# First layer's attention in single-pass parts: projections last in each step, output products scaled and added to x as they come

## The edit

- Every product of the stage but the transposes, the mask and one small bias product runs as three single-pass products of parts: high by high, high by rest, rest by high. ScalarE writes the rounded part of q, k, v, the transposed probabilities and the attended values, VectorE the rest; GpSimd writes the rests of the weights.
- Steps run over all heads without a hardware loop. Two steps make a duo of 256 query rows; the values of a duo are products 256 columns wide (128 for its last block of keys), half of them in each of two steps.
- The exponentials are no longer scaled. The output product of a duo runs in the loop, on rows that still lack the factor 1 / row sum, and one VectorE instruction for each tile multiplies it by that reciprocal and adds it to x. The gate is multiplied into w_o ahead (GpSimd), and the biases of v and of the output are added to x once before the loop, through a product of the v biases with w_o.
- The v projection serves two heads in one group; projection groups and output products share bank W, and the group is last in its step.
- Weights are laid out anew on the host (q, biases, k in one block, v of two heads in another), q's weights are scaled on ScalarE, and w_o is loaded in the first stage into the arena. The scaling and splitting buffers are single or double; the arena of the next stage is loaded when the last part of w_o has been read.
- The norm of the next stage runs tile by tile within the last head's steps.

The diff, additions only (the old bodies that they replace are printed above), cut to its core:

```diff
+    STEPS = HEADS * TILES
+    DUOS = STEPS // 2
+    PER = TILES // 2
     SCALE = float(np.float32(HD) ** np.float32(-0.5))
+    PASSES = ((0, 0), (0, 1), (1, 0))
     x, ht, ps = core.x, core.ht, core.ps
+    chunks = [(causal_blocks(u % TILES) + 3) // 4 for u in range(STEPS)]
+    before = [sum(chunks[:u]) for u in range(STEPS + 1)]
+    PLAN = {0: (0, "k1"), 1: (0, "q1"), 2: (0, "v1"), 3: (1, "k0"), 4: (1, "q0"), 5: (0, "v2"), 6: (0, "v3"),
+            8: (1, "k1"), 9: (1, "q1"), 10: (2, "k0"), 11: (2, "q0"), 14: (2, "v0")}
+    groups = [(0, "k0"), (0, "q0"), (0, "v0")]
...
+        h_part = [core.sb(f"h_part{m}", [P, KT, TOKENS], F32R, ctx) for m in range(2)]
+        qk_part = [[core.sb(f"qk_part{b}{m}", [P, 2, KT, HD], F32R, ctx) for m in range(2)] for b in range(2)]
+        wv_part = [core.sb(f"wv_part{m}", [P, KT, 2 * HD], F32R, ctx) for m in range(2)]
+        wo_part = [[core.sb(f"wo_part{b}{m}", [P, D], F32R, ctx) for m in range(2)] for b in range(2)]
+        q = [[core.sb(f"q{b}{m}", [P, TOKENS], F32R, ctx) for m in range(2)] for b in range(2)]
+        k = [[core.sb(f"k{b}{m}", [P, TOKENS], F32R, ctx) for m in range(2)] for b in range(2)]
+        v = [[core.sb(f"v{b}{m}", [P, TILES, HD], F32R, ctx) for m in range(2)] for b in range(3)]
+        pt = [[core.sb(f"pt{b}{m}", [P, TILES, 2 * P], F32R, ctx) for m in range(2)] for b in range(2)]
+        att = [[core.sb(f"att{b}{m}", [P, 2 * P], F32R, ctx) for m in range(2)] for b in range(2)]
+        wq = [core.sb(f"wq{b}", [P, KT * HD + 2], F32, ctx) for b in range(2)]
...
+        V = ps[:, 6, 0:2 * P]
         W = ps[:, 7, :]
+        def group_bank(n):
+            return T[0] if n == 1 else W
...
+            def bank_free(u, kind, n):
+                at = w_uses.index((u, kind, n))
+                if at > 0:
+                    _, last_kind, last = w_uses[at - 1]
+                    if last_kind == "group":
+                        pe.wait_ge(group_kept, last + 1)
+                    else:
+                        pe.wait_ge(added, 2 * last + 2)
+            def group(u, n):
+                h, what = groups[n]
+                c = int(what[1])
+                bank = group_bank(n)
+                if n != 1:
+                    bank_free(u, "group", n)
+                if what[0] == "v":
+                    pe.wait_ge(wv_rest, h // 2 + 1)
+                    pe.wait_ge(h_rest, c // 2 + 1)
+                    for j in range(2):
+                        t = (2 * c + j) * P
+                        for mh, mw in PASSES:
+                            for kk in range(KT):
+                                last = pe.matmul(bank[:, j * 2 * HD:(j + 1) * 2 * HD], h_part[mh][:, kk, t:t + P],
+                                                 wv_part[mw][:, kk, :], start=(mh + mw + kk == 0),
+                                                 stop=(mh == 1 and kk == KT - 1))
                 else:
+                    pe.wait_ge(qk_rest, h + 1)
+                    pe.wait_ge(h_rest, c + 1)
+                    for mw, mh in PASSES:
+                        for kk in range(KT):
+                            last = pe.matmul(bank, qk_part[h % 2][mw][:, "qk".index(what[0]), kk, :],
+                                             h_part[mh][:, kk, c * BANK:c * BANK + BANK],
+                                             start=(mw + mh + kk == 0), stop=(mw == 1 and kk == KT - 1))
                 last.then_inc(projected, 1)
+            def scores(u):
+                h, i = u // TILES, u % TILES
+                b = h % 2
+                if u >= 2:
+                    pe.wait_ge(exped, u - 1)
+                if i % 4 == 0:
+                    pe.wait_ge(group_kept, number[h, f"q{i // 4}"] + 1)
                 n = causal_blocks(i) * P
+                for mq, mk in PASSES:
+                    for c in range(0, n, BANK):
+                        e = min(n, c + BANK)
+                        pe.matmul(S[u % 2][:, c:e], q[b][mq][:, i * P:i * P + P], k[b][mk][:, c:e],
+                                  start=(mq + mk == 0), stop=(mq == 1 and e < n))
+                pe.matmul(S[u % 2][:, n - P:n], core.ident_bf[:], core.causal_bf[:], start=False,
                           stop=True).then_inc(scored, 1)
+            def turn(u):
+                i = u % TILES
+                pe.wait_ge(exped, u + 1)
+                for c in range(chunks[u]):
+                    at = before[u] + c
+                    if at >= 2:
+                        pe.wait_ge(turned_kept, at - 1)
                     for j in range(4 * c, min(4 * c + 4, causal_blocks(i))):
+                        last = pe.transpose(T[at % 2][:, j % 4 * P:j % 4 * P + P], probs[:, u % 2, j * P:j * P + P],
                                             core.ident[:])
                     last.then_inc(turned, 1)
+            def values(d, half):
+                h, a = d // PER, d % PER
+                if half == 0:
+                    if d == 0:
+                        pe.wait_ge(bo_added, 1)
+                    else:
+                        pe.wait_ge(att_kept, d)
+                    pe.wait_ge(turned_kept, before[2 * d + 1] + 1)
+                    pe.wait_ge(group_kept, v_number(h, a // 2) + 1)
+                else:
+                    pe.wait_ge(turned_kept, before[2 * d + 2])
+                    pe.wait_ge(group_kept, v_number(h, a) + 1)
+                for j in range((a + 1) * half, (a + 1) * (half + 1)):
+                    at = P if j == 2 * a + 1 else 0
+                    for mv, mp in PASSES:
+                        last = pe.matmul(V[:, at:], v[h % 3][mv][:, j, :], pt[d % 2][mp][:, j, at:],
+                                         start=(j + mv + mp == 0), stop=(mv == 1 and j == 2 * a + 1))
+                if half == 1:
+                    last.then_inc(valued, 1)
+            def out(u, d):
+                h = d // PER
+                pe.wait_ge(att_kept, d + 1)
+                pe.wait_ge(wo_rest, h + 1)
+                bank_free(u, "out", d)
+                for j in range(2):
+                    for ma, mw in PASSES:
+                        last = pe.matmul(W[:, j * D:(j + 1) * D], att[d % 2][ma][:, j * P:j * P + P],
+                                         wo_part[h % 2][mw][:], start=(ma + mw == 0), stop=(ma == 1))
                 last.then_inc(outed, 1)
+            def constants(heads):
+                for h in heads:
+                    last = pe.matmul(ps[:, 6, 0:D], bias_v[:, h:h + 1].to_broadcast([P, P]), wo[:, h, :], start=(h == 0), stop=(h == HEADS - 1))
+                return last
+            group(-1, 0)
+            group(-1, 1)
+            scores(0)
+            group(-1, 2)
+            pe.wait_ge(core.wo_in, 16)
+            pe.wait_ge(bias_in, 32)
+            constants(range(HEADS)).then_inc(constant, 1)
+            for u in range(STEPS + 3):
+                if u + 1 < STEPS:
+                    scores(u + 1)
+                if u < STEPS:
+                    turn(u)
+                if u >= 4 and u % 2 == 0:
+                    out(u, (u - 4) // 2)
+                if u >= 2 and u % 2 == 0 and u // 2 - 1 < DUOS:
+                    values(u // 2 - 1, 0)
+                if u >= 3 and u % 2 == 1 and (u - 3) // 2 < DUOS:
+                    values((u - 3) // 2, 1)
+                if u in group_at:
+                    group(u, group_at[u])
+            pe.wait_ge(turned_kept, before[STEPS])
+            for i in range(TILES):
+                norm.turn(pe, i, T)
...
+            def keep_group(n):
+                h, what = groups[n]
+                c = int(what[1])
+                bank = group_bank(n)
                 act.wait_ge(projected, n + 1)
                 if what[0] == "v":
+                    for b in range(2):
+                        last = act.activation(v[(h + b) % 3][0][:, 2 * c:2 * c + 2, :],
+                                              bank.rearrange("p (t b d) -> p b t d", t=2, b=2)[:, b], ACT.Copy)
                 else:
+                    to = (q if what[0] == "q" else k)[h % 2][0]
+                    at = KT * HD + (what[0] == "k")
+                    act.wait_ge(q_scaled, 2 * h + 2)
+                    last = act.activation(to[:, c * BANK:c * BANK + BANK], bank, ACT.Identity, bias=wq[h % 2][:, at:at + 1])
+                last.then_inc(group_high, 1)
...
+            def exps(u):
+                i = u % TILES
+                n = causal_blocks(i) * P
+                act.wait_ge(maxed, u + 1)
+                if u >= 2:
+                    act.wait_ge(turned, before[u - 1])
+                if u >= TILES:
+                    act.wait_ge(inverted, (u - TILES) // 2 + 1)
+                act.activation(probs[:, u % 2, 0:n], S[u % 2][:, 0:n], ACT.Exp, bias=nmax[:, u % 2:u % 2 + 1],
+                               accum_out=rsum[:, i:i + 1]).then_inc(exped, 1)
+            def keep_turned(u):
+                i = u % TILES
+                d = u // 2
+                for c in range(chunks[u]):
```

(203 more changed lines are left out.)

292 lines of the change are left out of this document (85 added, 207 removed).

## What the kernel has to compute

```python
h = _layernorm(x, axis=-1) * (1 + ca) + sa
q = (h @ w_q + b_q).reshape(B_, T_, 16, 128)          # k and v likewise
logits = jnp.einsum('bthd,bThd->bhtT', q, k) * jax.lax.rsqrt(jnp.float32(128))
logits = logits - 10000000000.0 * (1.0 - mask)        # mask: i >= j
weights = jax.nn.softmax(logits, axis=-1)
attn = jnp.einsum('bhtT,bThd->bthd', weights, v).reshape(B_, T_, 16 * 128)
x = x + ga * (attn @ w_o + b_o)                       # ga: a gate per feature
```

## Baseline

| | before |
|---|---|
| time, median of 3 | 1715.42 us (1713.39 to 1715.67) |
| the profiled execution, its own time | 1714.46 us |
| its span in the trace | 1712.8 us |
| TensorE busy | 1466.1 us (86%) |
| VectorE busy | 1026.5 us (60%) |
| ScalarE busy | 537.6 us (31%) |
| GpSimd busy | 221.1 us (13%) |
| mean granted TensorE clock | 0.911 |

### One profiled run, no edit

One profiled execution on the slowest core, in us unless ns is written; L12 is line 12 of the kernel. 1 busy time (PEld: TensorE's weight loads), 2 busy tenths in 40 slices (PEclk: granted clock), 3 DMA queues, 4 the chain that ended last, 5 costly groups with the idle time before them and its releaser, 6 DMA issues. The chain is left out here.

```text
span 1712.8 us, 23749 instructions
## 1 busy us (share of the span) xinstructions
PE 1466.1 (86%) x8010; PEld 1127.1 (66%) x8010; DVE 1026.5 (60%) x2226; ACT 537.6 (31%) x1220; POOL 221.1 (13%) x341
## 2 busy tenths in 40 slices
PE   6999999999999838608999999998989899898026
PEld 4788888888878726404777777776876566685014
DVE  3676666666672431164887878777243478542794
ACT  3333333333320102104444444434021355422401
POOL 1000000000000061362111211112000000000120
PEclk9999999999999775758999999999989999899557
DMA  4000000000000314502000000000210200000000
GB/s 176 13 19 9 9 18 9 18 9 18 0 19 2 145 35 143 199 14 71 22 7 1 28 1 22 0 1 1 93 56 0 83 1 1 13 1 25 0 0 25
DMA packets 17194, 56.10 MB, mean 33 GB/s; under 512 B 3946, under 2 KB 7866, under 8 KB 15968
## 3 DMA queue, kind: packets, MB, share of 16 engines
q1 hardware_dynamic: 10976, 47.96, 8.1%
q0 software_dynamic: 3840, 5.14, 0.9%
q10 hardware_dynamic: 2304, 2.10, 0.4%
HBM read 51.10 MB, written 9.44 MB: 35 GB/s over the span
## 5 line engine op out<-in xcount | busy, mean ns | idle before, releaser
L555 ACT ACTIVATE arena<-acc,nmax 128x128 f32<-128x128 f32 (+7 forms) x128 | 94.8, 741 | 280.0 <-DVE nmax L632 260.0
L477 PE MATMUL acc<-arena,v 128*128 128x128 f32 x1152 | 149.3, 275 | 0.0
L632 DVE TENSOR_REDUCE nmax<-acc 128x1 f32<-128x128 f32 (+7 forms) x128 | 96.8, 756 | 85.7 <-PE acc L456 84.0
L477 PEld LDWEIGHTS acc<-arena,v 128*128 128x128 f32 x1152 | 143.1, 192 | 5.0 <-issue 0.2
L455 PE MATMUL acc<-kt,arena 128*128 128x512 f32 (+3 forms) x384 | 145.2, 487 | 0.0
L180 ACT ACTIVATE ht<-acc,modc 128x128 f32<-128x128 f32 x128 | 49.5, 454 | 276.7 <-PE acc L170 276.2
L1422 PE MATMUL acc<-v,xn 128*128 128x256 f32 x576 | 135.3, 380 | 0.3 <-ACT o L1527 0.3
L1520 ACT ACTIVATE arena<-acc,nmax 128x256 f32<-128x256 f32 (+7 forms) x128 | 94.3, 739 | 109.0 <-DVE nmax L1639 108.5
L1422 PEld LDWEIGHTS acc<-v,xn 128*128 128x128 f32 x576 | 108.3, 190 | 15.8 <-ACT o L1527 0.5
L1392 PE MATMUL acc<-k,wmod 128*128 128x512 f32 (+3 forms) x288 | 109.9, 503 | 4.3 <-ACT arena L1520 2.4
L1639 DVE TENSOR_REDUCE nmax<-acc 128x1 f32<-128x256 f32 (+7 forms) x128 | 95.0, 755 | 29.4 <-PE acc L1393 23.2
(11 more groups left out here) (335 smaller groups left out, 2864.0 us busy)
## 6 DMA issues: line engine op xcount, KB each, us to landing
wexp<-in_l_wexp SPq DMA_DIRECT2D x16, 768.0 KB, 5.3
wmod<-in_wmod SPq DMA_DIRECT2D x4, 1536.0 KB, 7.6
early<-in_l_wqkv SPq DMA_DIRECT2D x14, 385.0 KB, 3.0
wo<-in_l_wo SPq DMA_DIRECT2D x2, 2048.0 KB, 7.9
arena<-in_arena SPq DMA_DIRECT2D x1, 3072.0 KB, 12.8
arena<-in_arena SPq DMA_DIRECT2D x1, 2310.0 KB, 8.6
slots_in<-zero SPq DMA_DIRECT2D x4, 512.0 KB, 13.3
rows<-slots_in ACTq DMA_DIRECT2D x16, 128.0 KB, 2.1
```

Source lines behind the costliest of these rows:

```text
L477: last = pe.matmul(V[:, (i % 4) * P:(i % 4) * P + P], v[b][:, j, :], probs_t[:, s % 2, j, :], start=(j == 0), stop=(j == causal_blocks(i) ...
L555: act.activation(probs[:, s % 2, 0:n], S[s % 2][:, 0:n], ACT.Exp, bias=nmax[:, s % 2:s % 2 + 1], accum_out=rsum[:, s % 2:s % 2 + 1]).then_ ...
L632: dve.tensor_reduce(nmax[:, s % 2:s % 2 + 1], S[s % 2][:, 0:n], AX_X, ALU.max, negate=True).then_inc(maxed, 1)
```

## Timing with the edit

New time over old: 1.0148, so slower.

| | before | after |
|---|---|---|
| time, median | 1715.55 us (4 runs, 1713.39 to 1716.60) | 1740.47 us (4 runs, 1735.33 to 1746.47) |
| ratio to before, 95% interval | | 1.0148 [1.0106, 1.0190] |
| the profiled execution, its own time | 1714.46 us | 1744.70 us |
| its span | 1712.8 us | 1743.1 us |
| TensorE, VectorE, ScalarE busy | 1466.1, 1026.5, 537.6 us | 1443.1, 1035.9, 677.2 us |

The changed kernel is slower by 1.5%. The profile after, in the timeline of TensorE (start us, us, line, operation, idle before), answers to the earlier trace rows: the first transposes of the loop, an output product, the last transposes, the last output product, and the first matmul of the next stage.

What follows compares the result with a forecast made beforehand. The prediction took the first layer's attention to be bound by TensorE. Loop from 46, 507 less 5 for groups done before it, and tail 8 gave 556 instead of 571: 15 us less, 1700 us, range 1660 to 1735.

Steps and rivals of the forecast that it cites:

- TensorE's work in a head: First layer's attention loop: TensorE's work was to stay near 28.5 us a head, with the output products taken in.
- The bank's waits: Bank of projections and outputs: a projection waits for two additions, about 1 us in five of sixteen steps, 2.7 us a head.
- "other" waits: Attention loop: waits elsewhere than behind the output products, put at some 0.5 us a head.
- the values: Value products on TensorE: from 72 instructions to 60 a head, 8.4 to about 7.5 us.
- the scores: Score products on TensorE: from about 8.0 to 6.9 us a head.
- the v projections: Projections of v on TensorE: from 3.7 to 3.0 us a head.
- 3.0 of outputs: Output products, 3.5 us a head in the tail, were to become 24 parts, 3.0 us a head in the loop.
- The loop was to start at 46: Start of the attention loop: from 46 us instead of 43.67; bias product priced at 7 us, splits at about 2.
- The tail: Behind the attention loop: the 59 us there were to shrink to about 8.
- The rival that the prediction named: Attention loop: narrow parts too dear or engines holding each other up, giving 1740 us; slower had chance 0.36.
- The first: TensorE: single-pass parts only 128 wide, 18 a head, cost as much as full precision or more; 1740 us, slower 0.36.
- The second: Loop: three engines, all above 70% busy, hold each other up by 2 to 3 us a head more; 1740 us, slower 0.36.

## Looking back

### Why the prediction was wrong: TensorE's work in a head added up too low, beside a shared PSUM bank

**The cause of the slower kernel.** The predicted time was 15 us less, 1700, with a range up to 1735; the kernel took 1740.47. What made it slower than the one before is the one PSUM bank through which both the projections and the new output products go. With the output products in another bank, at the price of one wait at the scores, the kernel took 1697.16 us, 0.990 of the one before. The shared bank costs 43 us, the rest of the change gains 18, and the sum is the measured 25. About half of the bank's cost is order: with VectorE's additions to x moved ahead of its subtractions of the turned blocks, in the still shared bank, the kernel took 1715.64.

**The bank's waits were foreseen, and nearly at their size.** The prediction said that a projection behind an output product waits for two additions queued behind turned blocks, about 1 us each in five of sixteen steps, which it put at 2.7 us a head (its own figures give 2.5), and it added about 0.5 us a head of other waits. In the trace the projections waited five times in sixteen steps, 0.74 us on average, and the outputs twice for a kept projection, 0.56 us on average. A bank of its own for the outputs made a pair of heads 5.6 us shorter, so the shared bank cost 2.8 us a head. With it gone TensorE still stood idle for 1.0 us a head. The waits of a head were thus 3.8 us in place of 3.2, 9 us more in sixteen heads, nearly all of them in the "other" waits. So the bank made the kernel slower, but it isn't what the prediction had wrong.

**TensorE's work was added up wrongly.** This is the largest step that failed. The prediction let the values fall by 0.9 us a head, the scores by 1.1, the v projections by 0.7, and took in 3.0 of outputs, from 29.2: that makes 29.5, and it wrote 28.5. Its base was 0.4 us too low as well: 29.2 is the average of the old loop, whose last heads hold fewer projections, and a head in steady state took 29.6 (59.22 us a pair). Measured were 29.9 (59.87 us busy in a pair, from the kernel whose outputs have their own bank). So 1.4 us a head were missing, 23 us in sixteen heads. The changed kernel's own trace shows 30.8 us busy and 2.9 idle in a head of 33.7, but its busy time also counts the ends of the products ahead of each of its ten stops in a pair, where the other kernel has three; by that split the work would be short by still more, and the waits would not be too small. Term by term the estimates nearly held. By the distances between the starts of the products the values fell by 0.75 us a head, the scores by 1.05 and the v projections by 0.65, and the outputs took 3.2. A single-pass part of 256 columns was put at 0.12 to 0.13 us, and nine of them take 1.07 us, from 247.82 to the next product at 248.89.

```profile
246.66 0.45 PE L486 MATMUL acc<-k,q 128*128 128x128 f32 x3
246.95 0.23 PE L488 MATMUL acc<-causal_bf,ident_bf 128*128 128x128 bf16 x1
...
247.82 1.24 PE L518 MATMUL acc<-pt,v 128*128 128x256 f32 x9
248.89 0.57 PE L486 MATMUL acc<-k,q 128*128 128x256 f32 x3
...
254.47 1.60 PE L518 MATMUL acc<-pt,v 128*128 128x256 f32 x12
255.91 1.60 PE L470 MATMUL acc<-h_part,qk_part 128*128 128x512 f32 x6
```

With 29.5 in its place the prediction's own sum would have been 1716, no gain, before any wait was mis-sized. Three passes instead of four sound like a quarter less work. In the loop they saved under 3 us a head, and the outputs taken into it cost 3.2. The gain is that about 60 us behind the old loop, nearly all of them output products, shrink to a short tail.

**Start and tail.** The loop was to start at 46. The prediction had priced the bias product at 7 us and the splits at 2, but its sum let the loop start only 2.3 us later than before. It started at 48.85; with 15 of the 16 heads left out of the bias product the next stage came 5 us sooner. The tail was put at 8 us behind the work of sixteen heads. From 48.85, sixteen heads of 33.7 us, less the same 5 us for groups done before, end at 583.1; the next stage starts at 595.27, 12.2 us later. The trace shows where: behind the last transposes come two output products that wait 1.58 and 0.93 us for the attended values, and 9.2 us pass from the last output product to the next stage, in which only the norms of the last tiles run. That is 4 us more than predicted for the tail and 3 for the start.

**The sum of the misses.** 23 for TensorE's work, 9 for waits, 4 for the tail and 3 for the start make 39 us, and the stage did end at 595.3 instead of the predicted 556. The time was off by 40; the last one isn't to be told from the spread of the runs.

**The rival that the prediction named.** It gave 1740 us for either of two cases. The first, that single-pass parts of 128 columns cost as much as full precision or more, is true of a single product: three parts take 0.29 us in the trace, from 246.66 to 246.95, and a full product of 128 columns about 0.22. But only six products a head are that narrow, so this is 0.4 us a head at most, and the prediction's price of 0.12 to 0.13 us a part covers it. The second, that busy engines, all above 70%, hold each other up by 2 to 3 us a head more, has the right time by another cause. VectorE was busy for 20.8 us of a head's 33.7 and ScalarE for 18.4, 62% and 55%, where 23 to 25 and 22 us had been counted. With the outputs in their own bank both did the same work in less time and TensorE waited less. With VectorE relieved of 27 us in all by full-precision output products the loop gained 3.

**The queue order.** That the projections stand last in their step was worth much: with them ahead of outputs and values, as they stood ahead of the values in the kernel before, it took 1789.50 us.

### What to carry to other kernels

- When work is moved from a tail into a loop, ask first which PSUM bank it writes and who frees it, and measure the time from the last product in it to its last reader, the reader's queue included. 0.8 us of products held this bank for 3.05 us in one case (309.43 to 312.48). A bank that stands idle for part of each step (here the scores' bank behind the exponentials) took the new tenant at the cost of one wait, 8.4 us in the whole loop.
- Where a bank has to be shared, let the engine that frees it do that first in its queue: the same instructions in another order gave 25 us in the medians here, 19 of them within the stage.
- Add up the steady-state loop from the terms a second time, from a pair in steady state, and count products at their measured spacing, not by passes: in a head 36 full products of 128 columns took 8.0 us, and the 60 single-pass parts that replaced them (12 of them 128 columns wide, the others 256) took 7.3.

### What the runs showed of the hardware

- By the distances between their starts, single-pass (fp32r) parts take 0.12 us with 256 columns and 0.23 with 512. Full float32 instructions, two to a product, take 0.11 for 128 columns and 0.22 for 256. The three parts of 128 columns start at 246.66, 246.72 and 246.84, and the next product at 246.95: the first, behind a part of 256 columns, takes 0.06 us, the other two 0.115 each. In a row of narrow parts a part is thus hardly cheaper than one of 256 columns. The rows of the second and third, from narrower windows:

```profile
246.72 0.39 PE L486 MATMUL acc<-k,q 128*128 128x128 f32 x2
...
246.84 0.27 PE L486 MATMUL acc<-k,q 128*128 128x128 f32 x1
```

- From 256 to 512 columns a part takes 0.11 us more, at a granted clock of 1.00 (2.4 GHz), so 128 columns alone would make some 0.06 by estimate, as the first of the three takes. The 0.115 of the others is thus set by something else than the columns; what it is was not tested. The Trainium skill, in "TensorE: Matmul & The Clock Gate", section "LDWEIGHTS (loading the stationary operand)", puts the load of a weight tile of 128 columns at 128 / 1.2, 107 ns by estimate, and 0.115 us of spacing nearly fits that; each such load shows as about 190 ns in the trace, so loads overlap with products, and the measured spacing decides.
- A VectorE instruction that scales and adds 256 columns from PSUM to x took 0.477 us (0.472 to 0.484), one that subtracts 256 columns 0.42.
